# The transposes of the first rows are split about the gate product and emptied ahead of the row statistics; no expert weights are converted among the first rows

### Which function is being tuned?

```python
x = x + mixer(layernorm(x))      # x: 2 x 8192 x 2048, f32
x = x + moe(layernorm(x))
# mixer: D_INNER = 4096
x_proj = einsum('btc,dc->btd', x, w_in)
xi, gate = split(x_proj, 2, axis=-1)
xc = causal_depthwise_conv(xi, conv_w, taps=4) + conv_b
h = silu(xc) * D * silu(gate)
return einsum('btd,cd->btc', h, w_out)
# moe: 8 experts, top 2 of a softmax, inner size 1024, and a shared
# gated expert with inner size 4096:
# routed + (silu(x @ gate) * (x @ up)) @ w_sh_down
```

### What does the change do?

The tiles that were transposed in pairs behind the gate product of items 2, 3 and 5 are now split: the first of each pair (tiles 4, 6, 9) goes between the xi product and the gate product, the second stays behind the gate product. VectorE and ScalarE empty the first right after they have read xi, and VectorE empties the second ahead of the row statistics of later tiles (it was behind them); ScalarE likewise ahead of the normalizations. At the start the statistics of tile 1 go ahead of the emptying of the halo's transposes. The four conversions that stood between the row scales of tiles 8 to 15 (2048 KB written each) are issued later, in the loop over the further weight blocks, which now has 21 in place of 17.

```diff
-CONV_A = 17
+CONV_A = 21
@@
-        LEAD = {2: [4, 5], 3: [6, 7], 4: [8], 5: [9, 10], 6: [11], 7: [12], 8: [13], 9: [14], 10: [15]}
+        MID = {2: 4, 3: 6, 5: 9}
+        LEAD = {2: 5, 3: 7, 4: 8, 5: 10, 6: 11, 7: 12, 8: 13, 9: 14, 10: 15}
@@ TensorE, item i
+                if i in MID:
+                    transposes_a(MID[i])
                 if i >= 2:
                     t.wait_ge(a_sg, i - 1)
                 for k in range(KD):
...
                 ins.then_inc(p_gt, 1)
-                for tile in LEAD.get(i, []):
-                    transposes_a(tile)
+                if i in LEAD:
+                    transposes_a(LEAD[i])
@@ VectorE
             def item_a(i):
                 xi_out(i)
+                if i in MID:
+                    out0_rows(pb0_a(MID[i]), xT, MID[i])
                 if i:
                     taps(i - 1)
                 if i >= 2:
                     h_out(i - 2)
+                if i in LEAD:
+                    out0_rows(pb0_a(LEAD[i]), xT, LEAD[i])
...
             stats_a(0)
+            stats_a(1)
             out0(PB0_H, rows3(xlh, KD, 3),
                  pb[0][:, 0:KD * 4].rearrange("p (k c) -> p k c", k=KD)[:, :, 0:3])
-            stats_a(1)
             stats_a(2)
...
                 item_a(i)
                 for tile in STATS.get(i, []):
                     stats_a(tile)
-                for tile in LEAD.get(i, []):
-                    out0_rows(pb0_a(tile), xT, tile)
@@ ScalarE
                 a.activation(acc[i % 2][:], xib[i % 2][:, 3:515], AF.Copy,
                              scale=cw[:, f * 4 + 3:f * 4 + 4]).then_inc(a_ac, 1)
+                if i in MID:
+                    out1_rows(MID[i], xT, MID[i])
                 if i:
                     conv_silu(i - 1)
...
                 item_a(i)
+                if i in LEAD:
+                    out1_rows(LEAD[i], xT, LEAD[i])
                 for tile in NORM.get(i, []):
                     norm_a(tile)
-                for tile in LEAD.get(i, []):
-                    out1_rows(tile, xT, tile)
@@ GpSimd
                 row_scales(128, st_a(tile), tile % 8)
-                if tile >= 8 and tile % 2 == 0:
-                    convert(conv)
-                    conv += 1
```

### What does the profiler show before the change?

One profiled execution on the slowest core, in us unless ns is written; L12 is line 12 of the kernel. 1 busy time (PEld: TensorE's weight loads), 2 busy tenths in 40 slices (PEclk: granted clock), 3 DMA queues, 4 the chain that ended last, 5 costly groups with the idle time before them and its releaser, 6 DMA issues.

```text
span 3708.6 us, 47296 instructions; the slowest of 8 cores (3674.5 to 3708.6 us)
## 1 busy us (share of the span) xinstructions
PE 3593.8 (97%) x18266; PEld 1678.5 (45%) x18266; DVE 977.4 (26%) x1800; ACT 554.8 (15%) x774; POOL 538.1 (15%) x731
## 2 busy tenths in 40 slices
PE   5999999999999999999999998999998999999998
PEld 2444444444444444444444443444443444444443
DVE  5655555555401332210010100010001211111111
ACT  3422222222100121000000000000000111111111
POOL 3200000000000111001101000000002333443332
PEclk9999999999999999999999999999999999999999
DMA  9895865989467787599999999678976798779474
GB/s 245 109 134 89 117 101 88 137 128 135 134 188 185 236 244 79 90 106 109 110 112 114 135 154 141 145 193 196 226 191 176 182 233 199 166 181 248 105 194 79
DMA packets 170114, 568.62 MB, mean 153 GB/s; under 512 B 47139, under 2 KB 80035, under 8 KB 151971
## 3 DMA queue, kind: packets, MB, share of 16 engines
q0 software_dynamic: 94528, 363.52, 61.8%
q1 hardware_dynamic: 63014, 176.77, 16.6%
q10 hardware_dynamic: 12352, 25.31, 1.9%
HBM read 1027.31 MB, written 205.07 MB: 332 GB/s over the span
## 4 chain that ended last, share of the span: by engine, by line
PE 90%; DMA 6%; DVE 2%; issue 1%; ACT 1%; another core or an unknown queue 0%; POOL 0%; DVEq 0%; POOLq 0%; ACTq 0%; SPq 0%
PE p L445 12%; PE p L403 12%; PE p L563 12%; PE p L469 12%; PE p L476 12%; PE p L419 11%; PE p L538 11%; PE p L584 7%; DMA out<-ysb,meta 3%; DMA ach<-ad 1%; DMA gua<-xwb,widx 1%; DVE bst L618 1%; DMA ring<-wi 1%; PE pb L514 0%; PE pb L509 0%
## 5 line engine op out<-in xcount | busy, mean ns | idle before, releaser
L403 PE MATMUL p<-xT,ring 128*128 128x512 bf16 x2048 | 471.5, 384 | 9.9 <-DMA ring<-wi 8.4
L469 PE MATMUL p<-x2T,ring 128*128 128x512 bf16 x2048 | 467.4, 382 | 13.9 <-DMA ring<-su 13.7
L476 PE MATMUL p<-x2T,ring 128*128 128x512 bf16 x2048 | 462.9, 379 | 1.2 <-DVE ab L755 1.2
L419 PE MATMUL p<-xT,ring 128*128 128x512 bf16 x2048 | 462.8, 379 | 0.0
L538 PE MATMUL p<-wd,ach 128*128 128x512 bf16 x2048 | 444.2, 380 | 4.0 <-DMA ach<-ad 3.0
L445 PE MATMUL p<-wo,hch 128*128 128x512 bf16 x2048 | 444.3, 379 | 1.6 <-ACT sga L933 1.6
L403 PEld LDWEIGHTS p<-xT,ring 128*128 128x128 bf16 x2048 | 202.0, 99 | 256.7 <-issue 23.0
L469 PEld LDWEIGHTS p<-x2T,ring 128*128 128x128 bf16 x2048 | 200.9, 98 | 258.7 <-issue 21.7
L538 PEld LDWEIGHTS p<-wd,ach 128*128 128x128 bf16 x2048 | 200.6, 98 | 247.2 <-issue 7.3
L476 PEld LDWEIGHTS p<-x2T,ring 128*128 128x128 bf16 x2048 | 200.3, 98 | 243.1 <-issue 1.7
L445 PEld LDWEIGHTS p<-wo,hch 128*128 128x128 bf16 x2048 | 199.8, 98 | 240.4 <-issue 2.1
(11 more groups left out here) (144 smaller groups left out, 2179.6 us busy)
## 6 DMA issues: line engine op xcount, KB each, us to landing
xwb<-xw POOLq DMA_DIRECT2D x42, 2048.0 KB, 48.2
ring<-wi POOLq DMA_DIRECT2D x32, 1024.0 KB, 14.6
hch<-hd SPq DMA_DIRECT2D x16, 2048.0 KB, 8.9
ring<-su POOLq DMA_DIRECT2D x32, 1024.0 KB, 34.9
ach<-ad SPq DMA_DIRECT2D x16, 2048.0 KB, 12.5
xrb<-x SPq DMA_DIRECT2D x48, 512.0 KB, 10.2
xra<-x SPq DMA_DIRECT2D x16, 1024.0 KB, 19.3
hd<-hb SPq DMA_DIRECT2D x64, 256.0 KB, 13.0
```

Of the source, the lines that this page charges most:

```text
L403: ins = t.matmul(p[po][:], w[:, k * 128:(k + 1) * 128], xs(xT, k)[:, c * 512:(c + 1) * 512], start=k == 0, stop=k == KD - 1)
L419: ins = t.matmul(p[po + 1][:], w[:, (KD + k) * 128:(KD + k + 1) * 128], xs(xT, k)[:, c * 512:(c + 1) * 512], start=k == 0, stop=k == KD - 1)
L469: ins = t.matmul(p[po][:], w[:, k * 128:(k + 1) * 128], xs(x2T, k)[:, c * 512:(c + 1) * 512], start=k == 0, stop=k == KD - 1)
L476: ins = t.matmul(p[po + 1][:], w[:, (KD + k) * 128:(KD + k + 1) * 128], xs(x2T, k)[:, c * 512:(c + 1) * 512], start=k == 0, stop=k == KD - 1)
```

### What were the times without the change?

| | before |
|---|---|
| median | 3709.47 us |
| lowest | 3708.99 us |
| profiled execution, its own time | 3710.16 us |
| span of its slowest core | 3708.6 us |
| spans of the 8 cores | 3674.5 to 3708.6 us |
| PE busy | 3593.8 us, 97% of the span |
| DVE, ACT, POOL busy | 26%, 15%, 15% |
| PE share of the chain that ended last | 90% |
| mean granted TensorE clock, by core | 0.989 to 0.992 |

### What was predicted before the run?

TensorE, 97% busy, was taken to bound the kernel almost everywhere except the head of the input projection. Some 24 us of waits and lower clock there, less three remainders of about 2 us, left about 18: 3691.5 us, 8 in 10 between 3677 and 3705.

### Faster or slower?

About level: a run takes 0.49% less time than it did.

| | before | after |
|---|---|---|
| ratio after / before | | 0.9951, 95% interval 0.9938 to 0.9963 |
| profiled execution, its own time | 3710.16 us | 3687.80 us |
| span of its slowest core | 3708.6 us | 3686.2 us |
| output projection starts, median (range) of the 8 cores | 983.5 (982.3 to 984.7) us | 963.2 (961.3 to 965.5) us |

The ratio takes 18.2 us from 3709.47 us, to 3691.3 us (by its interval 3686.5 to 3695.7 us). Executions in which a die ran at a lower clock are left out of it; with them, the plain median of 12 timed executions is 3722.35 us against 3710.63 us before, and says nothing of the change.

A forecast was written before the change was run, and what follows sets the result against it.

The forecast's parts named there:

- 18 us forecast: Head of the input projection: gain left after the waits that stay, about 18 us; the stages behind simply start earlier.
- 24 us to be won: Head of the input projection: waits for VectorE 17.5 us, for ScalarE 1.51 us, lower clock 4.9 us, some 24 us.
- 6 us that stay: Input projection: about 2 us of the first wait, 2 us before chunk 1, 2 us for a lower-clock product.
- The price of the lower clock: xi products behind the waits: 5.61 and 6.49 us against 3.61 at full clock, costing 4.9 us more.
- the wait for item 3's weights: Item 3: last weight load lands near 72.2 us, at most 6.3 us gained, about 2 us of wait left.
- the wait ahead of the first item of chunk 1: Chunk 1 still needs tile 7 emptied behind item 3: an estimated 2 us of wait.
- one product at the lower clock: Head of the input projection: one product will probably still run at the lower clock, 2 us.
- two items of slack away: Items with statistics: VectorE has some 9 us of work against TensorE's 8 us, but is two items of slack away.
- The conversions count for nothing: Four conversions move to a loop where TensorE hardly waits for weights, ring loaded a pair of blocks ahead: 0 us.
- The strongest way to the other side: Conversions compete with projection's weight and h traffic, or TensorE draws a lower clock later: gain lost and more, 3714 us.

### Why was the prediction right on the time, and where it was off?

An item is one block of 128 columns on one chunk of 512 rows: an xi product and a gate product of 16 matmuls each, 3.61 us apiece at full clock. "Output projection" is the next stage, and its start tells what the head of the kernel gained.

**Main cause.** The time ended 0.49% (interval 0.37 to 0.62%) below that of before, because TensorE no longer waits for the emptying of a transposed tile among the first rows: 17.5 us of such waits are gone, and with them most of the lower clock behind them, 6.8 us. With nothing of the conversions touched, the new order and the split together start the output projection at 963.0 us, against 983.5 us before; with only the conversions moved it starts at 983.5 us. From there on TensorE is the bound nearly everywhere, and about that much reaches the end: 18.2 us by the ratio. The profiled executions show 22.4 us from slowest core to slowest core, but these are different cores; on core 7 it is 17.6 us (3703.8 to 3686.2 us), and on core 0 nothing (3674.5 and 3675.6 us), because there shared expert up took 916.0 us in place of 901.6 us, with a granted clock of 0.90 in its first 82 us (0.97 in its first 62 us before), and the routed experts were slower too. A second execution of the changed kernel took 903.0 us for that stage on core 0, and cores 4 and 5 of the kernel before lost as much in it (918 us), so this is spread between executions and not shown to come from the change.

**The size, 18 us forecast.** It was put as 24 us to be won less 6 us that stay. Both terms were somewhat small. Over the stretch from item 2 to item 8, TensorE idled for 19.37 us before, as forecast (17.5 us for VectorE and 1.5 us for ScalarE, with 0.37 us more for ScalarE). The price of the lower clock was mis-sized: 4.9 us were counted, from two products of 5.61 and 6.49 us. It was 8.2 us: the busy time in the stretch fell by 6.78 us, and one product still ran 1.4 us too long after the change. So 27.6 us could be won, not 24. Left out were the transposes right behind the waits (1.01 to 1.06 us for eight in place of 0.61 us) and a third product (4.28 us in place of 3.62 us):

```profile
122.14 4.28 PE L403 MATMUL p<-xT,ring 128*128 128x512 bf16 x16
```

The head gained 21.03 us where 18 us had been forecast; the measured time, 3691.3 us by the ratio, lies next to the 3691.5 us forecast by luck. The interval of the ratio runs from a gain of 13.8 us to one of 23.0 us and holds both numbers, and beside a kernel before that spread more, in the later sessions, the changed kernel had a ratio of 0.9908 and the one with its conversions back 0.9919.

**What would stay, 6 us forecast.** It was 6.5 us: the wait for item 3's weights 1.77 us (2 forecast), the wait ahead of the first item of chunk 1 3.26 us (2 forecast), and one product at the lower clock, 5.03 against 3.61 us, 1.4 us (2 forecast). The slow product was not one of those behind the old waits, though, but item 2's, behind a wait of 5.13 us for its weights. The weight loads set the time here: item 2 waited 3.11 us for them before and began at 60.07 us, against 60.51 us after, so nothing that was won ahead of item 2 was kept.

**VectorE "two items of slack away".** This step was too easy. Both row statistics of item 2 stand ahead of VectorE's reading of item 3's xi, which in the changed kernel began at 79.25 us although the product was done at 76.57 us (72.96 + 3.61). Its timeline of DVE:

```profile
75.44 2.47 DVE L622 BATCH_NORM_STATS2 bst<-xra 128x6 f32<-128x512 f32 x4
79.25 0.69 DVE L672 CAST xib<-p 128x512 bf16<-128x512 f32 x1
```

ScalarE's silu and its emptying of tile 7 hang on that. TensorE had tile 7 transposed by 82.46 us:

```profile
81.85 0.61 PE L367 MATMUL pb<-ident,xba 128*128 128x128 bf16 x8
```

and ScalarE began to empty it at 84.46 us, so by this trace about 2 of the 3.26 us come from there; no run tried it. The changed kernel's timeline of ACT:

```profile
83.36 0.72 ACT L948 ACTIVATE ev<-acc,cb_s 128x512 bf16<-128x512 f32 x1 [1.65 <-DVE acc L684]
83.98 0.58 ACT L941 ACTIVATE sga<-p 128x512 bf16<-128x512 f32 x1
84.46 1.00 ACT L915 COPY xT<-pb 128x1024 bf16<-128x1024 bf16 x1
```

ScalarE first waits for VectorE's taps (1.65 us), and only behind two silus empties the tile.

**The conversions count for nothing.** Right, in both directions. Moved alone they leave the start of the output projection at 983.5 us. Put back into the changed kernel they filled the DMA engines (share 1.01 against 0.04 from 90 to 130 us) while TensorE stayed busy for 40.00 of 40 us, and side by side the two kernels took 3681.0 and 3684.1 us. The strongest way to the other side had two halves. That the conversions would compete with the later traffic did not show beyond these 3.1 us. Nor did a lower clock later show beyond the spread told above: the cores' mean granted clock was 0.992 to 0.994 after, against 0.989 to 0.992 before. From the start of the output projection to its end the median core took 2716.6 us, 7 us more than before (2709.6 us), but a second execution of the same kernel took 2701.9 us.

**Which part did it.** The prediction did not say. Each of the two edits alone gives about 15 of the 20 us: with only the order changed the output projection starts at 967.6 us, with only the split (and moved conversions) at 968.4 us, with both at 963 us, from 983.5 us. They are substitutes: the first lets the emptying come sooner, the second gives it a product's time to happen. The small third edit, the statistics of tile 1 ahead of the halo's emptying, was not tried alone; it is in all variants of the changed kernel and not in the one with only the order changed. Since items 1 and 2 waited for their weights in both kernels (3.68 and 3.11 us before, 3.30 and 5.13 us after), it can hardly have moved what came behind them.

The Trainium skill, "PSUM — Partial Sum Buffer", PSUM bank collisions raise a hardware error, states as a rule to guard PSUM by semaphores per bank and quadrant of 32 partitions, with a guard per bank as the simple version, and not by address. The 8.39 us wait before, released by VectorE's copy out of `pb[0]` into `xT`, is such a guard in the trace. Here it would be needed even without that rule, since a half tile fills the whole of `pb[0]` (128x1024 bf16) and the next transposes write over it.

### What carries over to other kernels?

When the bounding engine waits for a buffer, look at what the engine that empties it does first: moving some 7 us of statistics behind a 0.7 us copy, or putting a product between two uses of the buffer, each won about 15 us, and both together only 20. Add to such a wait the slow time behind it, all of it: 6.8 us of lower clock came on top of 14.3 us of idle time. Conversions that raised the DMA share from 0.04 to 1.01 cost nothing measurable here, issued when the first weights had landed; so moving them was not worth doing.

### What did the runs show of the hardware?

Short waits did not always lower the clock. A wait of 3.18 us was followed by a product of 5.25 us (the changed kernel with its emptying put back behind the statistics), one of 3.26 us by a product at full clock, 3.61 us, on the slowest core of the changed kernel; on core 0 of the same execution the product at that place took 5.11 us:

```profile
80.31 0.61 PE L361 MATMUL pb<-ident,xba 128*128 128x128 bf16 x8 [0.96 <-DVE xT L636]
81.18 0.61 PE L367 MATMUL pb<-ident,xba 128*128 128x128 bf16 x8 [0.27 <-ACT xT L915]
85.05 5.11 PE L405 MATMUL p<-xT,ring 128*128 128x512 bf16 x16 [3.26 <-ACT xT L915]
```

Core 0 had two more waits just ahead, of 0.96 and 0.27 us; whether they made the difference was not tried. So the length of a wait of some 3 us does not by itself tell whether a slow product follows, and the 1.4 to 1.6 us that it cost in these runs should be counted as possible, not as fixed.
